# A two-layer graph network with experts: joined gate and experts, an earlier join of maxima, and one-hot tiles made on TensorE

**Profile.** How to read it: one execution, slowest core, us unless ns; L and a number is a source line. 1 busy time by engine, 2 the same in 40 slices (tenths; PEclk the granted TensorE clock), 3 DMA queues, 4 the chain that set the end, 5 groups by cost and what they waited for, 6 DMA issues and landing times. The chain is left out here.

```text
span 2466.5 us, 37975 instructions
## 1 busy us (share of the span) xinstructions
PE 1675.7 (68%) x8599; PEld 1123.3 (46%) x8599; DVE 1858.9 (75%) x3856; ACT 1423.5 (58%) x5186; POOL 1014.2 (41%) x1067
## 2 busy tenths in 40 slices
PE   3864677787887756051999903957777777767198
PEld 0432455555555543050666601535555555544066
DVE  5877899999999957823545386879999999975731
ACT  1421498999999983250212211249999999983231
POOL 1322666666766700003000050077777777730013
PEclk9886798989998988555999956979999899988599
DMA  2112877777777832013222111277777777750131
GB/s 79 52 39 74 247 223 218 228 213 236 233 231 228 212 50 65 29 50 140 87 93 90 60 58 45 93 237 229 225 224 222 224 224 224 222 105 7 39 117 40
DMA packets 157932, 352.25 MB, mean 143 GB/s; under 512 B 32387, under 2 KB 68072, under 8 KB 157234
## 3 DMA queue, kind: packets, MB, share of 16 engines
q0 software_dynamic: 74048, 240.50, 33.2%
q1 hardware_dynamic: 83698, 109.61, 14.2%
HBM read 316.05 MB, written 33.95 MB: 142 GB/s over the span
## 5 line engine op out<-in xcount | busy, mean ns | idle before, releaser
L986 POOL DMA_INDIRECT L_att_ring<-kv_table,other_node x880 | 862.1, 980 | 494.9 <-issue 253.1
L1260 ACT ACTIVATE L_att_ring<-L_att_ring 128x64 f32<-128x64 f32 (+1 forms) x3520 | 803.4, 320 | 0.1
L1341 PE MATMUL L_att_pA<-L_att_ring,L_att_oh 128*128 128x260 f32 (+1 forms) x1760 | 515.2, 435 | 173.7 <-DVE L_att_ring L1145 61.9
L1341 PEld LDWEIGHTS L_att_pA<-L_att_ring,L_att_oh 128*128 128x128 f32 x1760 | 344.8, 211 | 295.9 <-issue 246.3
L1303 PE MATMUL L_att_pQ<-q_place,L_att_ohT 128*128 x2640 | 388.4, 294 | 47.5 <-issue 26.5
L1303 PEld LDWEIGHTS L_att_pQ<-q_place,L_att_ohT 128*128 128x128 bf16 x2640 | 253.0, 104 | 159.1 <-issue 98.0
L1052 DVE TENSOR_TENSOR L_att_ring<-L_att_pQ,L_att_ring 128x1024 f32<-128x1024 f32 x220 | 267.4, 1215 | 23.3 <-DMA L_att_ring<-kv_table,other_node 14.5
L1061 DVE TENSOR_REDUCE L_att_s<-L_att_ring 128x16 f32<-128x1024 f32 (+1 forms) x220 | 266.1, 1210 | 0.5
L1159 DVE TENSOR_TENSOR sums<-L_att_pA,sums 128x260 f32 (+1 forms) x440 | 185.9, 423 | 54.7 <-PE L_att_pA L1341 32.8
L1246 ACT ACTIVATE L_att_oh<-iota,low_of_node 128x128 f32<-128x128 f32 x664 | 209.6, 386 | 0.0
L1917 POOL DMA_INDIRECT combine_y<-expert_out,place x25 | 39.9, 1596 | 306.8 <-PEq L1909 296.4
(11 more groups left out here) (428 smaller groups left out, 2535.6 us busy)
## 6 DMA issues: line engine op xcount, KB each, us to landing
L_att_rows<-low_of_edge SPq DMA_DIRECT2D x112, 256.0 KB
experts_w<-in_L_ffn_w SPq DMA_DIRECT2D x16, 1024.0 KB
L_att_rows<-type_of_edge SPq DMA_DIRECT2D x56, 256.0 KB
L_att_ring<-kv_table,other_node POOLq DMA_INDIRECT x880
kv_table<-L_qkv SPq DMA_DIRECT2D x52, 256.0 KB, 2.0
L_att_starts<-segment_starts SPq DMA_DIRECT2D x336, 4.0 KB
expert_in<-gate_zeros SPq DMA_DIRECT2D x4, 1024.0 KB
experts_x<-expert_in SPq DMA_DIRECT2D x8, 512.0 KB
```

The costliest lines, as they stand in the source:

```text
L986: nc.gpsimd.indirect_dma_start(out=ring[:, sl % RING, 0:2 * D], out_offset=None, in_=dram.kv, in_offset=bass.IndirectOffsetOnAxis(ap=c.oth ...
L1260: last = nc.scalar.activation(v, v, ACT.Copy, scale=ring[:, i, 2 * D + h:2 * D + h + 1])
L1341: last = nc.tensor.matmul(pA[gp % 2][:, :], oh[j][:, i, :], ring[:, gq % RQ * QUAD + i, D:2 * D + H], start=i % 2 == 0, stop=i % 2 == 1)
```

**Starting point.**

| what | value |
|---|---|
| median of 3 runs | 2481.29 us |
| the profiled execution, its own time | 2469.23 us |
| its span in the trace | 2466.5 us |
| DVE busy | 1858.9 us (75%) |
| PE busy | 1675.7 us (68%) |
| ACT busy | 1423.5 us (58%) |
| POOL busy | 1014.2 us (41%) |
| mean granted TensorE clock | 0.859 of full |

**Computes.**

```python
# attention (layer 0: 4 heads with a relation term, layer 1: 8 heads without)
mod_k = K[src] + 0.2 * rel[:, None, :]            # layer 0; layer 1: K[src]
scores = einsum('ehd,ehd->eh', Q[dst], mod_k)
seg_max = segment_max(scores, dst)
ex = exp(scores - seg_max[dst])
agg = segment_sum(ex[:, :, None] * V[src], dst) / segment_sum(ex, dst)

# feed-forward of layer 0: 8 experts, capacity C = 489 tokens each
logits = h @ gate_w + gate_b                      # h = layernorm(x)
idx = argmax(softmax(logits)); prb = its probability
pos = rank of the token among those of its expert
buf = zeros((8, C, 256)).at[idx, pos].set(h)      # tokens beyond C dropped
ybuf = relu(buf @ w1 + b1) @ w2 + b2              # per expert, 256 -> 1024 -> 256
x = x + nan_to_num(ybuf[idx, min(pos, C-1)] * prb * kept)
```

**Change tried.** Three things are changed. (1) Layer 0's attention gets an order of its own (`early_phase`): scans and join come one quad earlier in each phase, and the sums of quads 0 and 1 follow in the same phase. (2) Layer 1's one-hot tiles are no longer computed from `iota`; TensorE multiplies the slices of `ohT` by a bf16 identity into one PSUM bank, and ScalarE copies the bank out, into 6 buffers instead of 4. The transposed scores take the bank of the maxima again, with one more wait. (3) The gate and experts stages are one stage: h is written once, loops over tiles are unrolled, expert weights load at the start, the edge sort starts before the gate's choice and ends within the experts; the first expert product covers 489 columns instead of 512. Combine keeps all 25 tiles in SBUF and cleans each group with 6 VectorE operations instead of 8.

```diff
-    SCALAR_ONEHOTS = (0, 1, 3)
+    SCALAR_ONEHOTS = (0, 1, 3) if layer == 0 else ()
+    ONEHOTS = CQ if layer == 0 else 6
...
         else:
-            own = ps("pS", [C, P], F32)
+            pO = ps("pO", [P, QUAD, P], F32)
+            ident16 = sb("ident16", [P, P], BF16)
...
@@ make_ohT, VectorE
+                        if layer == 1:
+                            dve.wait_ge(oh_turned, min(2 * (hh - 1), QUADS))
...
@@ VectorE, layer 0 (layer 1 keeps the old order, without onehot)
+                def early_phase(p, e):
+                    if p < CHUNKS:
+                        make_ohT(2 * p + 1)
+                    relations(p, 0)
+                    scans(e)
+                    accumulate(e - 1, 2, 0)
+                    product(p, 0)
+                    accumulate(e - 1, 2, 1)
+                    head_sums(p, 0)
+                    join(e)
+                    relations(p, 1)
+                    accumulate(e - 1, 3, 0)
+                    product(p, 1)
+                    accumulate(e - 1, 3, 1)
+                    head_sums(p, 1)
+                    if p < CHUNKS:
+                        make_ohT(2 * p + 2)
+                    rescale(e)
+                    weight(e, 0)
+                    relations(p, 2)
+                    product(p, 2)
+                    accumulate(e, 0, 0)
+                    head_sums(p, 2)
+                    accumulate(e, 0, 1)
+                    weight(e, 2)
+                    onehot(e, 2)
+                    relations(p, 3)
+                    accumulate(e, 1, 0)
+                    product(p, 3)
+                    accumulate(e, 1, 1)
+                    head_sums(p, 3)
...
@@ ScalarE, layer 1
+                def copy_onehot(k, j):
...
+                    act.wait_ge(oh_turned, gq + 1)
+                    if gq >= ONEHOTS:
+                        act.wait_ge(agg_done, 2 * (gq - ONEHOTS) + 2)
+                    nc.scalar.activation(onehot_of(k, j)[:, :, :], pO[:, :, :], ACT.Copy).then_inc(oh_made[j], 1)
...
+                        spread_flags(k + 1)
+                        exponents(k)
+                        weight(k, 1)
+                        copy_onehot(k + 1, 2)
+                        weight(k, 3)
+                        copy_onehot(k + 1, 3)
+                        copy_onehot(k + 2, 0)
+                        copy_onehot(k + 2, 1)
...
@@ TensorE
                     if k:
                         pe.wait_ge(fw_done, k)
+                        pe.wait_ge(diff_done, k)
...
+                def turn_onehot(k, j):
...
+                    if gq:
+                        pe.wait_ge(oh_made[(j - 1) % CQ], (gq - 1) // CQ + 1)
+                    for i in range(QUAD):
+                        last = nc.tensor.matmul(pO[:, i, :], ohT[gq // 2 % 2][:, 0, at + i * P:at + (i + 1) * P],
+                                                ident16[:, :], start=True, stop=True)
+                    last.then_inc(oh_turned, 1)
...
+                def early_phase(p, e):
+                    q_of_edges(p, 0)
+                    turn_scores(e)
+                    sums(e - 1, 2)
+                    turn_maxima(e)
+                    q_of_edges(p, 1)
+                    sums(e - 1, 3)
+                    q_of_edges(p, 2)
+                    sums(e, 0)
+                    q_of_edges(p, 3)
+                    sums(e, 1)
+
+                def late_phase(p, e):
                     q_of_edges(p, 0)
                     turn_scores(e)
                     sums(e - 1, 1)
                     sums(e - 1, 2)
                     q_of_edges(p, 1)
                     turn_maxima(e)
+                    turn_onehot(p, 0)
                     sums(e - 1, 3)
+                    turn_onehot(p, 1)
                     q_of_edges(p, 2)
                     q_of_edges(p, 3)
+                    turn_onehot(p, 2)
                     sums(e, 0)
+                    turn_onehot(p, 3)
...
@@ the joined stage, SyncE
+                load_weights(0)
+                load_weights(1)
+                sp.wait_ge(sent, NT * 16)
+                load_tokens(0)
+                load_tokens(1)
...
+                    if e == LAST_TURN + 1:
+                        store_rows(sp, s, b, dram, 1)
...
@@ the joined stage, TensorE
+                turn(0)
+                for t in range(TB):
+                    turn(t + 1)
+                    pe.wait_ge(gT_ready, t + 1)
+                    for k in range(C2):
+                        last = nc.tensor.matmul(pG[:, t, :], gT[t % 2][:, k, :], gw[:, k, :], start=k == 0,
+                                                stop=k == C2 - 1)
+                    last.then_inc(logits_done, 1)
+                    if t == COUNTS_AT:
+                        sort_counts_tensor(nc, pe, c, s, b)
...
-                            last = nc.tensor.matmul(pH[f % 2][:, :], w1[u][:, k, f * P:(f + 1) * P], xT[:, k, :],
+                            last = nc.tensor.matmul(pH[f % 2][:, 0:CAP], w1[u][:, k, f * P:(f + 1) * P], xT[:, k, 0:CAP],
...
@@ the joined stage, VectorE: choose() is the gate's choice and ends in placed
                 def meanwhile(point):
                     if point == 5:
-                        outputs(0)
-                    elif point == 9:
-                        outputs(1)
-                    elif point >= 12 and (point - 12) % 3 == 0:
-                        outputs(2 + (point - 12) // 3)
-
+                        choose()
+                    for e in range(EX):
+                        if TURN_AT.get((e, 2)) == point - 10:
+                            outputs(e)
+
+                norm_vector(nc, dve, c, norm, c.x)
+                dve.wait_ge(gate_loaded, 48)
                 dve.wait_ge(edges_in, 32)
                 st = sort_vector(nc, dve, c, s, b, src_i, dst_i, None, meanwhile)
-                outputs(EX - 1)
+                outputs(LAST_TURN)
                 sorted_fields(nc, c, dve, st, s, b, 1)
+                for e in range(LAST_TURN + 1, EX):
+                    outputs(e)
...
@@ combine, VectorE
-                    st.link(nc.vector.tensor_tensor(good, whole, whole, ALU.is_equal))
-                    st.link(nc.vector.copy_predicated(kept, good, whole))
-                    st.link(nc.vector.tensor_scalar(good, kept, LIMIT, None, ALU.is_gt))
-                    st.link(nc.vector.copy_predicated(kept, good, limit[:, 0, :, :]))
-                    st.link(nc.vector.tensor_scalar(good, kept, -LIMIT, None, ALU.is_lt))
-                    st(nc.vector.copy_predicated(kept, good, limit[:, 1, :, :]))
...
+                    st(nc.vector.tensor_scalar(endless, mine, 0.0, 0.0, ALU.mult, ALU.not_equal))
+                    st(nc.vector.tensor_scalar(near[:, :, :], mine, 1e4, -1e4, ALU.min, ALU.max))
+                    st(nc.vector.tensor_tensor(number, mine, mine, ALU.is_equal))
                     st.sync()
...
+                    st.link(nc.vector.copy_predicated(mine, endless, near[:, :, :]))
+                    st.link(nc.vector.tensor_tensor(total[:, :, :], x, mine, ALU.add))
+                    st.link(nc.vector.copy_predicated(x, number, total[:, :, :]))
```

More of the change, by code:

```diff
@@ L905, in stage_attention @@
         ohT = [sb(f"ohT{u}", [P, TABLES, HALF * P], BF16) for u in range(2)]
-        oh = [sb(f"oh{j}", [P, QUAD, P], F32) for j in range(CQ)]
+        oh = [sb(f"oh{j}", [P, QUAD, P], F32) for j in range(ONEHOTS)]
         s = [sb(f"s{u}", [P, H, SPC], F32) for u in range(2)]
@@ L963, in place, with onehot_of @@
             return slice(r, r + QUAD)
+        def onehot_of(k, j):
+            return oh[(CQ * k + j) % ONEHOTS]
         def live_slots(k):
             return QUAD * len(quads_of(k))
-        pS = pM[0:C, 0:P] if layer == 0 else own[:, :]
+        pS = pM[0:C, 0:P]
         of_edges = pM[:, S:S + C]
@@ L1129, in onehot @@
                 def onehot(k, j):
-                    if not quad_live(k, j) or j in SCALAR_ONEHOTS:
+                    if not quad_live(k, j) or layer == 1 or j in SCALAR_ONEHOTS:
                         return
@@ L1170, in _ @@
                                           c.ident[0:C, 0:C].rearrange("p (h s) -> p h s", h=H)).then_inc(cleared, 1)
+                if layer == 1:
+                    nc.vector.tensor_copy(ident16[:, :], c.ident[:, :]).then_inc(cleared, 1)
                 st = Steps(dve, joined)
                 make_ohT(0)
-                for p in range(CHUNKS + 2):
-                    e = p - 1
+                def early_phase(p, e):
[30 more added lines that the diff above has]
+                def late_phase(p, e):
                     if p < CHUNKS:
@@ L1204, in _ @@
                     weight(e, 2)
+                for p in range(CHUNKS + 2):
+                    if layer == 0:
+                        early_phase(p, p - 1)
+                    else:
+                        late_phase(p, p - 1)
                 dve.wait_ge(acc_done, PAIRS)
@@ L1265, in _ @@
                 spread_flags(0)
-                for k in range(CHUNKS):
```

(133 more changed lines are left out.)

276 lines of the change are left out of this document (101 added, 175 removed).

**After the run.** New time over old: 0.9888, so faster.

The changed kernel takes 2452.66 us (median of 4 runs, 2452.24 to 2454.38) against 2481.32 us of the kernel before: the ratio is 0.9888, with a 95% interval of 0.9871 to 0.9905. It is 28.7 us faster; 61 us had been forecast, with a range that ended at 2455 us and held the time only at its edge.

What follows compares the result with a forecast made beforehand. No single engine was taken to bound the whole kernel; each stage was summed by itself. Gains of 22 + 41 + 4 = 67 us gave 2414 us, taken as 2420 us for shared loads and queues, range 2385 to 2455 us.

Steps and rivals of the forecast that it cites:

- Layer 0, the earlier join: Layer 0's attention: VectorE and ScalarE near full, so 0.8 us less for each of 27.5 chunks, 22 us.
- Gate to combine: Gate, experts and combine: loads and sort start under the scatter, shorter experts' tail, fewer combine operations; 41 us in all.
- The experts begin: Between gate and experts: weight loads, edge load and sort start move under the scatter, TensorE begins experts about 19 us sooner.
- The experts' stretch: Experts: the sort's fields and stores leave the tail, 9 us, and 489 of 512 columns save 5 us.
- the products with 489 columns: Experts: covering 489 of 512 columns saves 5 us.
- Combine and the projections behind it: Combine: a quarter of VectorE's 27 operations in a 40 us window go, and the gather becomes the limit: 8 us.
- the gather was to become the limit: Combine: with a quarter of VectorE's operations gone, the gather would set the pace; 8 us gained.
- Layer 1, the failed step: Layer 1's attention: next chunk's queries behind the copy after a quad's weights, a loop of about 20.5 us; 4 us gained.
- the strongest way to a slower kernel: Layer 1's attention: TensorE stalled by ScalarE's copies stretches a chunk 3.2 us, losing 88 us, about 2506 us; slower 0.05.
- What was shed: Layer 1's ScalarE: 4 x 3 distance and 3 Relu operations a chunk go, four copies come, 3 us less net.
- GpSimd's own pace: Layer 1's attention: 361 slots at about 1.26 us, so a chunk falls from 21.3 to 20.2 us at best.

**Why the prediction was wrong.**

**Direction and size.** Faster was forecast, 2420 us, and the kernel is faster, but by 28.7 us of the 61. The main cause of the missing gain is one wait in layer 1's attention: TensorE, which runs its list in order, stood about 3 us in every chunk (16 slots in four quads; 59.7 us in 20 chunks) at the product that turns the chunk's last one-hot tile, until ScalarE had done 32 weight operations (6.87 us) and a copy, and only then could it start the next chunk's query products and sums. Layer 1's attention rose from 632.5 to 695.0 us. With that one TensorE call moved behind the next chunk's queries the kernel took 2387.1 us against 2473.1 us of the kernel before in the same session, and the stage 629.4 us; with ScalarE's copy moved ahead of the weights instead, 2386.7 us and 633.8 us. TensorE's added work is not the cause: with the one-hot tiles made as before and the turning products run all the same, with no wait for ScalarE, it was 2397.5 us and 644.1 us, against 2394.4 us and 637.2 us without these products.

**Layer 0, the earlier join: 22 us forecast, 24.0 measured.** The reason given, VectorE and ScalarE near full and only the idle tenth to be had, agrees with the traces: VectorE went from 37.1 to 38.5 busy us of 40 in the same window. The size is in part luck. From the first join to the last a chunk fell from 23.3 to 22.6 us, where 0.8 us off 22.7 had been forecast, and this gives 19.3 us; another 5.7 us came because the first join came that much sooner after the first gather, which the forecast had not counted. The earlier join was not run alone.

**Gate to combine: 41 us forecast, 51.4 measured.** The experts begin 18.2 us sooner (19 forecast). The experts' stretch is 19.9 us shorter (14 forecast): from their last product to combine's first gather it takes 5.5 us instead of 18.0 us (12.5 us less, 9 forecast), and the products with 489 columns take 110.3 us instead of 115.7 us (5.4 us less, 5 forecast). Combine and the projections behind it are 13.3 us shorter (8 forecast). In combine one step missed: the gather was to become the limit. It did not, though it came close: VectorE went from group to group with at most 0.16 us of pause, and that one was for the last gathered tile. The six operations of one group in the timeline after the change are

```profile
1390.65 0.83 DVE L2012 TENSOR_SCALAR combine_mask<-combine_y 128x1280 int32<-128x1280 f32 x1
1391.40 0.83 DVE L2013 TENSOR_SCALAR combine_near<-combine_y 128x1280 f32<-128x1280 f32 x1
1392.15 1.47 DVE L2014 TENSOR_TENSOR combine_mask<-combine_y 128x1280 int32<-128x1280 f32 x1
1393.65 1.59 DVE L2016 COPY_PREDICATED combine_y<-combine_mask,combine_near 128x1280 f32<-128x1280 int32 x1
1395.28 1.49 DVE L2017 TENSOR_TENSOR combine_total<-x,combine_y 128x1280 f32<-128x1280 f32 x1
1396.80 1.58 DVE L2018 COPY_PREDICATED x<-combine_mask,combine_total 128x1280 f32<-128x1280 int32 x1
```

and a group takes 7.8 us where it took 11.1 us in the kernel before; VectorE's run over the five groups fell from 54.0 to 39.0 us, and 13.3 us of these 15 show in the stretch.

**Layer 1, the failed step: "a loop of about 20.5 us by my estimate. I count 4 us gained".** The loop had been seen: the next chunk's queries behind a copy behind a quad's weights. It was mis-sized by 3.4 us: it measures 23.9 us, more than the 21.3 us of a chunk before, so that it set the pace. The forecast gave only its total, so which of its parts was taken too short cannot be read from it. Measured from one end of the join to the next, the parts are 0.9 us to the first weight, 6.8 us of weights, 0.6 us for the copy, 0.8 us for the turn, 2.7 us for the 12 query products, 1.2 us until the first sums of quad 1, which VectorE's list wants ahead of its next product, reach VectorE, and 10.9 us of VectorE up to the end of the join. Two of them hold time that no sum of undisturbed durations has: the query products took 2.74 us, as the clock had just fallen, where twelve at a granted clock of 1.00 took 1.48 us in the kernel before, and VectorE was busy in only 9.8 of its 10.9 us, with two pauses of 0.3 and 0.4 us among the rest. A loop that comes out within some per cent of the chunk it stands in had to be followed event by event, or priced as a loss with a real chance. The forecast named this loop as the strongest way to a slower kernel, with 3.2 us a chunk, and gave a slower kernel 5 in 100. From the first join of the stage to the last a chunk grew by 2.4 us (21.4 to 23.8 us), and the gains elsewhere alone kept the kernel faster.

**What was shed brought little.** ScalarE was relieved of some 3 us a chunk, as forecast. With the turn moved and the wait gone its share fell to 315 of 400 us, from 374, and the stage still took 629.4 us, 3.1 us less than in the kernel before and 7.8 us less than with the old one-hot tiles in the same kernel (637.2 us). So with the loop opened the forecast of 4 us for this stage would nearly have held. Its reason is not borne out to the end: GpSimd's own pace was to bound a chunk at 20.2 us, but the chunk stayed at 21.3 us and GpSimd still waited 22.2 us of 430 for ring slots. What holds the chunk there is open.

**The clock.** The forecast had no term for it. TensorE's granted clock was 1.00 while it stood still for 2.95 us and 0.52 in the 3.55 us behind. With the same wait filled by 24 unused products it was 1.00 throughout the same stretches, a chunk of the stage fell by about 0.9 us, the stage from 695.0 to 670.5 us, and the kernel took 2426.1 us. So the wait was paid twice, as time in which nothing ran and as products at half speed right behind it. The Trainium skill, "TensorE: Matmul & The Clock Gate", Part 1, says that "the default state is throttled, and activity releases the throttle". The two traces agree with it: 0.52 behind the standstill, 1.00 behind the filled wait. It is not the mean clock that tells the kernels apart: over 400 us of the stage it was 0.93 before the change, after it, and with the turn moved. What a fall costs depends on whether others wait for the products that it hits.

**Not tried.** The first and the third part of the change were not run apart; the split of their gains rests on the trace, where barriers part the stages. Why layer 1's attention takes 637.2 us with the old tiles in the new surroundings and 632.5 us in the kernel before is open.

**What to carry to other kernels.**

An engine that runs its list in order passes every wait on to all that stands behind it. Before a cross-engine wait is added, write down the whole circle (here exponentials, weights, copy, turn, queries, sums, scores, join) and compare its length with the period; if the two are close (here 20.5 us by estimate, 21.3 us the period, 23.9 us measured), put the waiting operation behind what the other engine needs next. Here one call moved by one place was worth 66 of 695 us, and nearly the same (61 us) could be had at the other end of the wait.

When a stage gets slower and the busy share of every engine falls, look for such a circle, not for a costly operation.

**What the runs showed of the hardware.**

In three chunks in a row TensorE stood still for 2.9 us, after a stretch at a granted clock of 1.00, and the next 3.6 us ran at 0.52 to 0.54. Twelve bf16 query products then took 2.74 us; at 1.00 twelve took 1.48 us in the kernel before. There, behind a standstill of 2.0 us, the granted clock was 0.59 for 3.4 us, and eight f32 sum products took 3.62 us; eight elsewhere in layer 1 of the changed kernel took 2.31 us at 1.00. Unused products in the wait took 24.5 us off a stage of 695 us; moving the turn, so that work of the kernel fills the wait, took 65.6 us off.

A ScalarE copy of a 128x512 f32 tile out of PSUM took 587 ns, a Relu of the same size within SBUF 630 ns in the kernel before. With 16 products of 128x128 bf16 added to each chunk (31.4 us of TensorE's time for 312 of them, so 44 us for all 440 by this estimate), and nothing waiting for their results, the stage was 6.9 us slower in the traces and the kernel 3.2 us by its median, the shared bank included.
